# Second pass of a two-pass convolution block: x and out in groups of three and four chunks, each load behind its own store, and one addition for two tiles

**Profiler page.** How to read it: one execution, slowest core, us unless ns; L and a number is a source line. 1 busy time by engine, 2 the same in 40 slices (tenths; PEclk the granted TensorE clock), 3 DMA queues, 4 the chain that set the end, 5 groups by cost and what they waited for, 6 DMA issues and landing times.

```text
span 2715.1 us, 41236 instructions
## 1 busy us (share of the span) xinstructions
PE 2518.3 (93%) x13892; PEld 1360.1 (50%) x13892; DVE 2402.6 (88%) x4151; ACT 2221.5 (82%) x2722; POOL 1632.9 (60%) x740
## 2 busy tenths in 40 slices
PE   1999999999999999999998988899989988999888
PEld 0555555555555555555554444444444444444444
DVE  7898988989889898898957989999999999999897
ACT  4777777777777777778755999999999999999997
POOL 3666666676666767666653555555555555555554
PEclk9999999999999999999998999999999999999999
DMA  8999999999999999999992999999999999999997
GB/s 282 260 279 281 280 280 279 273 281 279 282 276 273 281 280 281 279 281 272 280 255 112 348 375 372 383 389 373 369 374 388 372 372 398 378 368 370 370 380 276
DMA packets 705696, 853.95 MB, mean 315 GB/s; under 512 B 472752, under 2 KB 560944, under 8 KB 705584
## 3 DMA queue, kind: packets, MB, share of 16 engines
q1 hardware_dynamic: 705584, 852.55, 96.2%
HBM read 470.81 MB, written 264.24 MB: 271 GB/s over the span
## 4 chain that ended last, share of the span: by engine, by line
PE 59%; ACT 18%; DMA 9%; DVE 5%; issue 5%; POOL 3%; SPq 1%; ACTq 0%; DVEq 0%
PE g_ps L1039 25%; PE y_ps L1025 9%; PE y_ps L1027 9%; PE y_ps L1026 9%; DMA xbuf<-x 9%; ACT arena L934 6%; ACT arena L915 4%; POOL arena L803 3%; ACT y_sb L950 2%; ACT y_ps L941 2%; DVE xbuf L704 2%; ACT g_ps L941 1%; ACT arena L929 1%; DVE arena L680 1%; PE g_ps L1025 1%
## 5 line engine op out<-in xcount | busy, mean ns | idle before, releaser
L1039 PE MATMUL g_ps<-arena 128*128 128x256 f16 (+2 forms) x4480 | 761.7, 321 | 0.6 <-DMA arena<-arena 0.6
L803 POOL TENSOR_TENSOR arena<-arena 128x896 f16<-128x896 f32 x160 | 410.3, 2564 | 545.9 <-DVE arena L680 545.9
L763 POOL TENSOR_TENSOR arena<-xbuf,arena 128x896 f16<-128x896 f32 x224 | 534.6, 2399 | 338.9 <-ACT arena L842 207.7
L1039 PEld LDWEIGHTS g_ps<-arena 128*128 128x128 f16 x4480 | 438.3, 98 | 323.3 <-issue 2.2
L827 ACT ACTIVATE xbuf<-xbuf,coef 128x448 f32<-128x448 f32 (+1 forms) x640 | 529.8, 899 | 0.0
L1025 PE MATMUL y_ps<-arena,d_hi 128*128 128x448 f16 x1408 | 502.2, 357 | 0.0
L1026 PE MATMUL y_ps<-arena,d_hi 128*128 128x448 f16 x1408 | 501.9, 356 | 0.0
L1027 PE MATMUL y_ps<-arena,d_lo 128*128 128x448 f16 x1408 | 501.7, 356 | 0.0
L418 DVE BATCH_NORM_STATS2 x_stats<-xbuf 128x6 f32<-128x448 f32 x896 | 488.2, 609 | 9.3 <-DMA xbuf<-x 9.2
L463 DVE TENSOR_TENSOR arena<-xbuf,arena 128x896 f16<-128x896 f32 (+1 forms) x160 | 317.8, 1986 | 63.9 <-DMA arena<-arena 58.4
L842 ACT CAST arena<-xbuf 128x1792 f16<-128x1792 f32 (+1 forms) x160 | 364.7, 2279 | 0.1
(11 more groups left out here) (123 smaller groups left out, 4609.2 us busy)
## 6 DMA issues: line engine op xcount, KB each, us to landing
xbuf<-x SPq DMA_DIRECT2D x154, 1792.0 KB, 12.7
out<-xbuf SPq DMA_DIRECT2D x96, 1792.0 KB, 10.1
xbuf<-x SPq DMA_DIRECT2D x140, 896.0 KB, 6.4
y_scratch<-y_sb SPq DMA_DIRECT2D x64, 896.0 KB, 5.9
y_sb<-y_scratch SPq DMA_DIRECT2D x32, 896.0 KB, 12.2
arena<-y_scratch SPq DMA_DIRECT2D x32, 896.0 KB, 13.8
out<-xbuf SPq DMA_DIRECT2D x32, 896.0 KB, 12.5
arena<-arena SPq DMA_TRANSPOSE x128, 9.6
```

Source lines behind the costliest of these rows:

```text
L763: last = p.tensor_tensor(at[:, 1, ct:ct + step], xbuf[:, h, ct:ct + step, unit_cols(u)], at[:, 0, ct:ct + step], ALU.subtract)
L803: p.tensor_tensor(split[:, (NF * j + r) % SPLITS, 1, CH:CT], g2[:, (NF * j + r) % 2, CH:], split[:, (NF * j + r) % SPLITS, 0, CH:CT], ALU. ...
L1039: return t.matmul(out, left, right, start=start, stop=False, skip_group_check=True)
```

**Starting point.**

- median of three runs: 2717.36 us
- the profiled execution: 2717.03 us, span 2715.1 us
- TensorE (matmul) busy: 2518.3 us, 93%
- VectorE busy: 2402.6 us, 88%
- ScalarE busy: 2221.5 us, 82%
- GpSimd busy: 1632.9 us, 60%
- DMA queue 1, share of 16 engines: 96.2%
- DMA, mean over the span: 315 GB/s
- chain that ended last: PE 59%, ACT 18%, DMA 9%, DVE 5%

**Reference program.**

```python
g = group_norm(x, groups=32)                       # per image and group of 16 channels, no affine part
kernel = conv[:, 0, 0][arange(512)[None, :] + arange(512)[:, None]]   # 512 x 512, W[o, i] = taps[o + i]
y = einsum('bchw,oc->bohw', g, kernel)             # a 1x1 convolution
y = (y - mean(y, (0, 2, 3))) * rsqrt(var(y, (0, 2, 3)) + 1e-5) * gamma + beta   # batch norm over all images
out = x + relu(y)
```

**Patch.** Three things differ in the second pass. The fourteen chunks of a pair travel in four groups, (0, 1, 2), (3, 4, 5, 6), (7, 8, 9) and (10, 11, 12, 13), where they travelled in eight trips of one or two. With `TRIP_LAG = 0`, SyncE stores a group, asks for y of its spilled chunks, waits until that store has landed, and loads the group's x for the next pair before it goes on to the next group. The eight PSUM banks are one tensor, in the same order of use, so that VectorE adds x to the two tiles of a row in one operation of 2 x 448 elements; the semaphore `added` counts rows instead of tiles. The first pass does the same as before.

```diff
--- before.py
+++ after.py
@@ -18,8 +18,8 @@
 W_MAX = 1024.0
 SPILLED = (5, 6, 12, 13)
 KEPT = ((1, 2), (1, 2))
-TRIPS = ((0, 1), (5, 6), (2, 3), (4,), (7,), (8, 9), (12, 13), (10, 11))
-TRIP_LAG = 2
+TRIPS = ((0, 1, 2), (3, 4, 5, 6), (7, 8, 9), (10, 11, 12, 13))
+TRIP_LAG = 0
 RELU_AT = (((0, 0), (0, 1)), ((0, 2), (0, 3)), ((1, 0), (1, 1)), ((1, 2), (1, 3)), ((2, 0), (2, 1)), ((2, 2), (2, 3)),
            ((3, 0),), ((3, 1), (3, 2)), ((3, 3),), ())
 ADD_AT = {2: 0, 4: 1, 6: 2, 9: 3}
@@ -63,7 +63,7 @@
     assert CT == 4 and FORMED[:2] == [0, 1] and len(RELU_AT) == NF
     TRIP_OF = {l: trip for trip, ls in enumerate(TRIPS) for l in ls}
     RESULTS = [(len(TRIPS) - 1, -1)] + [(trip, 0) for trip in range(len(TRIPS) - 1)]
-    assert sorted(TRIP_OF) == list(range(U)) and TRIPS[-1] == tuple(FORMED[-2:])
+    assert sorted(TRIP_OF) == list(range(U)) and set(FORMED[-2:]) <= set(TRIPS[-1])
     assert all(ls[0] // NCH == ls[-1] // NCH for ls in TRIPS)
 
     pairs = "(j h) (t p) s -> j h p t s"
@@ -148,11 +148,12 @@
         b_t = sb("b_t", [P, CT])
         bn_a = sb("bn_a", [P, CT])
         bn_b = sb("bn_b", [P, CT])
-        grams = [ctx.enter_context(nc.psum_tensor(f"g_ps{i}", [P, 512], F32)) for i in range(3)]
-        banks = [ctx.enter_context(nc.psum_tensor(f"y_ps{i}", [P, 512], F32)) for i in range(CT)]
-        stat_ps = ctx.enter_context(nc.psum_tensor("stat_ps", [P, 512], F32))
-
-        banks2 = [grams[1], banks[0], grams[2], banks[1], grams[0], banks[2], stat_ps, banks[3]]
+        ps_all = ctx.enter_context(nc.psum_tensor("ps_all", [P, NBANK2, 512], F32))
+
+        banks2 = [ps_all[:, i, :] for i in range(NBANK2)]
+        grams = [banks2[4], banks2[0], banks2[2]]
+        banks = [banks2[1], banks2[3], banks2[5], banks2[7]]
+        stat_ps = banks2[6]
         V_BANK = [0, 1, 2, 0]
         V_BEFORE = [(2, 3), (4, 1)]
 
@@ -362,9 +363,9 @@
                 k, offset = RESULTS[q]
                 for l in TRIPS[k]:
                     if l in SPILLED:
-                        sp.wait_ge(added_spill, NSP * j + SPILLED.index(l) + 1)
+                        sp.wait_ge(added_spill, NSP * (j + offset) + SPILLED.index(l) + 1)
                     else:
-                        sp.wait_ge(added, CT * (NF * (j + offset) + FORMED.index(l) + 1))
+                        sp.wait_ge(added, CH * (NF * (j + offset) + FORMED.index(l) + 1))
                 there, here = trip(out_v, j + offset, k)
                 sp.dma_start(there, here).then_inc(out_done[k], 16)
 
@@ -380,8 +381,8 @@
                         continue
                     store_out(j, q)
                     for l in TRIPS[RESULTS[q][0]]:
-                        if l in SPILLED and not last:
-                            load_y(j + 1, SPILLED.index(l))
+                        if l in SPILLED and not (last and RESULTS[q][1] == 0):
+                            load_y(j + RESULTS[q][1] + 1, SPILLED.index(l))
                     if q >= TRIP_LAG and not (first and q == TRIP_LAG):
                         k, offset = RESULTS[q - TRIP_LAG]
                         if not (last and offset == 0):
@@ -683,17 +684,17 @@
             def seed2(j, r, row, early):
 
                 if not early:
-                    dve.wait_ge(added, CT * (NF * j + r - 2) + 2 * row + 2)
+                    dve.wait_ge(added, CH * (NF * j + r - 2) + row + 1)
                 dve.wait_ge(both2_done, CH * (NF * j + r) + row + 1)
                 v.tensor_copy(bank2(NF * j + r, 2 * row + 1)[:, 0:N], bank2(NF * j + r, 2 * row)[:, 0:N]).then_inc(seeded2, 1)
 
             def add_formed(j, r, row):
 
-                l = FORMED[r]
-                for place in range(2 * row, 2 * row + 2):
-                    xk = xbuf[:, l // NCH, ORDER[place], cols(l % NCH)]
-                    dve.wait_ge(relu_ready, CT * (NF * j + r) + place + 1)
-                    v.tensor_tensor(xk, bank2(NF * j + r, place)[:, 0:N], xk, ALU.add).then_inc(added, 1)
+                l, n = FORMED[r], NF * j + r
+                at = (CT * n + 2 * row) % NBANK2
+                xk = xbuf[:, l // NCH, row::CH, cols(l % NCH)]
+                dve.wait_ge(relu_ready, CT * n + 2 * row + 2)
+                v.tensor_tensor(xk, ps_all[:, at:at + 2, 0:N], xk, ALU.add).then_inc(added, 1)
 
             def add_spilled(j, l):
 
@@ -1077,7 +1078,7 @@
                 if row == 0:
                     pe.wait_ge(sum_lo2_ready, n + 1)
                 if not (first and r < 2):
-                    pe.wait_ge(added, CT * (n - 2) + 2 * row + 1)
+                    pe.wait_ge(added, CH * (n - 2) + row + 1)
                 else:
                     pe.wait_ge(v_used, V_BEFORE[r][row])
                 form_half(bank2(NF * j + r, 2 * row)[:, 0:N], split[:, (NF * j + r) % SPLITS], "both", row).then_inc(both2_done, 1)
```

**Forecast.** The prediction saw little slack in any engine in the second pass, least in the DMA engines (29.5 MB and 78.3 us per pair). It summed 2717 - 32 + 4 = 2689, say 2690 us, range 2660 to 2730.

**Effect.** Change in run time: +0.62%.

After the change the kernel takes 2734.63 us (median of four, 2731.65 to 2737.08) where the kernel before took 2717.28 us in the same comparison: the ratio is 1.0062, with a 95% interval of 1.005 to 1.0074. It is slower, by about 17 us. The profiled executions have spans of 2731.3 and 2715.1 us, 16.2 us apart.

The account below looks back on a forecast made before the run.

Parts of the forecast that it names:

- the price of a hand-over at which the DMA queue runs dry: Second pass, behind the two groups without spilled chunks: the load waits for its store's landing, estimated 2.5 us each.
- what the larger groups bring: Second pass: no single-chunk transfers of x left, so 29.5 MB at 420 GB/s take 70 us a pair.
- the size of the break: Second pass, two hand-overs per pair with no y load queued: 2.5 us each, giving 75 to 76 us a pair.
- the sum: Second pass: 2.0 us a pair over 16 pairs, 32 us less.
- strongest counter-case: Queue empty 5 us at both unfilled hand-overs: 80 us a pair, x late, near 2748 us; slower had chance 0.25.
- whether x would come in time: Second pass: x still comes about two chunks before it is needed, so its waits stay off the path.
- the joint addition: VectorE in the second pass: two tiles in about 1.1 us instead of 616 + 617 ns, about 0.25 us less per chunk.
- the new pace: Second pass: transfers, and the engines too, come down to some 75 to 76 us a pair, from 78.3 us.
- The tail: After the last addition: the last store carries four chunks instead of two, 1.8 MB more, 4 us more.

**Why the prediction was wrong.**

The forecast was 2690 us (2660 to 2730), faster at 0.64; measured were 2734.63 us, slower by 0.62%. The step that failed is the price of a hand-over at which the DMA queue runs dry: 2.5 us was put down, about 4 us were measured.

**The main cause.** With the change, SyncE may load a group's x only when that group's store has landed, and it issues nothing else meanwhile. Twice in every pair of images (behind the stores of chunks 0 to 2 and 7 to 9) nothing is queued behind the store, and the DMA runs dry at the hand-over: in slices of 2 us the rate goes 427, 293, 16, 137, 417 GB/s. Each dry hand-over costs about 4 us. In three kernels with the same bytes in the second pass and two, four and six dry hand-overs per pair, a pair took 78.96, 85.35 and 95.46 us: 3.2 us for each in the first step, 5.1 in the second, which also went from four large groups to eight small trips. With the eight trips of before kept, and only each load moved up to its own store's landing, the kernel went from 2716.73 to 2953.96 us (ratios to the kernel before of 0.9992 and 1.0867).

So with the large groups the transfers alone need about 79 us per pair, more than the 78.13 us that a pair took before: in the run where nothing waited for y any more a pair still took 78.96 us, and the time from a load of four chunks to the next load was the same whether the store between them went out 0.5 us behind the first (20.5 us) or 2.5 to 5.4 us (20.4 us, in the change's kernel), so a late addition there cost nothing. The pair takes 79.26 us after the change, and fourteen pairs at 1.13 us more are 15.8 of the 16.2 us between the two profiled executions.

**Right as a rate, not shown as a reason: what the larger groups bring.** It was said that without the single-chunk transfers and their short pieces the rate would hold 420 GB/s outside the breaks, so that a pair's 29.5 MB are 70 us. After the change the slices between the breaks read 410 to 437 GB/s, apart from short dips behind each break (306, 383; 387, 284). But the dips of the kernel before (242, 301, 254 and 45 GB/s) were read as the single-chunk transfers, and for three of the four that is not so. The packets of a single chunk are the ones of 1.8 KB. These are the slices from 2016, 2068, 2026 and 2074 us in its trace (the third is 4 us long, the others 2 us):

```profile
DMA packets 388, 0.77 MB, mean 383 GB/s; under 512 B 15, under 2 KB 370, under 8 KB 388
DMA packets 409, 0.82 MB, mean 411 GB/s; under 512 B 16, under 2 KB 343, under 8 KB 409
DMA packets 351, 1.21 MB, mean 303 GB/s; under 512 B 16, under 2 KB 16, under 8 KB 350
DMA packets 31, 0.09 MB, mean 45 GB/s; under 512 B 6, under 2 KB 6, under 8 KB 31
```

The first two slices are mostly short pieces (370 of 388 and 343 of 409 packets under 2 KB) and move 383 and 411 GB/s; the last two have next to none (16 and 6) and move 303 and 45. The one at 254 (2032 us) has none either; only the one at 242 (2004 us) has them. At 303 and 45 the queue had run low or dry because the next store waited for an addition. The store is issued as the addition in front of it ends:

```profile
2026.92 0.62 DVE L696 TENSOR_TENSOR xbuf<-y_ps,xbuf 128x448 f32<-128x448 f32 x1
2027.61 0.38 SPq L369 DMA_DIRECT2D out<-xbuf  x1
2075.08 0.61 DVE L696 TENSOR_TENSOR xbuf<-y_ps,xbuf 128x448 f32<-128x448 f32 x1
2075.76 0.38 SPq L369 DMA_DIRECT2D out<-xbuf  x1
```

So the engines, and not only the DMA, set the pace of the kernel before in these places, and the rows give no sign that longer pieces alone would have won much.

**Wrong: the size of the break.** The prediction put the two uncovered hand-overs at 2.5 us each, so 75 to 76 us per pair. No row stood behind the 2.5 us. They are about 4 us each by the periods above (4.1 by the slope, (78.96 - 70) / 2 = 4.5 against plain transfer). That term decides the sign. With 2 x 2.5 us the loop is 75 us and under the pace of before; with 2 x 4 to 4.5 us it is 78 to 79 us, at it or over it. (From 78.3 us to 75 to 76 us would be a gain of 2.3 to 3.3 us per pair; the sum took 2.0, without a reason given.) The size can be read at one break of the change's kernel, in slices of 0.4 us from 2045 us:

```profile
GB/s 417 417 417 430 430 430 430 417 403 202 27 47 0 0 0 0 188 81 202 309 390 430 417 430 430 430 430 403 417 430 363 349 296 215 228 242 385 390 439 408
```

The rate leaves 400 GB/s at 2048.6 us, the landing is seen by SyncE at 2050.45, and 400 GB/s are back at 2053.4. So 1.85 us of the break lie ahead of the landing, and 2.95 us between the next issue and full flow. Against 425 GB/s, 3.4 us of transfer are lost; a further dip (215 to 296) follows some 4 us later, worth 0.8 us. The prediction's strongest counter-case, an empty queue of 5 us each and 2748 us, had the right limit, the loop of transfers; the size lay between the two, and it was y that came late and not x.

The Trainium skill, page "DMA: Bandwidth & Descriptors", section "Anatomy of one DMA — SWDGE (gpsimd) path", puts the fixed part of a transfer issued by GpSimd near 2.0 us and most of it into the receipt of the last write, which must arrive before the semaphore counts. The trace, in which SyncE issues the transfers, agrees that a store is reported well after its traffic thins out (1.85 us above). For the whole hand-over from SyncE the measurement decides: about 4 us, as the next load's start is in it as well.

**Missed: y of chunk 12 comes late.** The prediction asked whether x would come in time and found that it would, and ScalarE no longer waited for it. It did not follow y. In the kernel with the change, y of chunk 12 is asked for behind a load of 2.7 MB and a store of 3.7 MB and lands 21 us later, and ScalarE stood for it once per pair, 41.3 us in 900. But this is the smaller part. With the use of y put one step later that wait was gone, and the time was still 2728.13 us (ratio 1.0036, 1.0023 to 1.0048), 78.96 us per pair: SyncE stood at the landings for 797.6 of 900 us, and for the additions only 27. The 3.4 us per pair of waiting were worth 0.3 us, because the loop of transfers stood right behind them: the late y was a mark of that loop more than a cause.

**Right as a duration, wrong as a gain: the joint addition.** It takes 1084 ns (1.1 us was forecast) for two of 616 ns. It was counted as bringing the engines down to the new pace. Alone, with the trips of before, it gave 2716.73 us (ratio 0.9992, 0.9982 to 1.0002), no difference beyond the interval, and VectorE waited the difference away in front of ScalarE. With the groups alone and two additions the kernel took 2738.27 us, not to be told apart from the change as a whole.

**The end.** The tail was put at 4 us for two more chunks in the last store; it grew by 2.4 us. That term had the right sign, and changed little.

**What stays open.** A single 0.9 MB load of y behind a store did not shorten the break, though at 420 GB/s it is 2.2 us of work: one behind each of four stores gave 85.35 us per pair, where two behind two of them gave 78.96 us. In slices of 0.4 us, the rate in that kernel stood at 18 to 54 GB/s from 2027.2 to 2029.6 us, across the landing at 2028.63:

```profile
GB/s 430 376 484 358 502 358 504 341 484 376 484 376 323 54 18 36 18 36 18 287 54 108 376 340 448 358 466 343 466 376 466 399 466 340 466 376 466 323 430 269
```

Spread over 16 engines, 430 GB/s are 27 each, so about one engine's worth of work was still moving, as if one had fallen behind while the others had finished both the store and the y; which engine, the rows do not tell. The Trainium skill, page "DMA: Bandwidth & Descriptors", section "Why a DMA increments its semaphore by 16 and not by 1", has only the full count, from all the engines, as the sign that the data have landed, which fits a landing set by the slowest engine. Why one should be slower was not tried. Nor was a kernel with the large groups and no dry hand-over measured: with each load put off until the next group had been stored, x came late and the kernel took 3058.5 us. That the dry hand-overs cost is shown by adding them, not by taking them away. What set the pace of the kernel before as a whole is not settled either.

**What to carry to other kernels.**

When a load may start only after its own store has landed, count the hand-overs that have nothing queued behind them, and price each from a trace, about 4 us here, before counting what longer pieces bring. The kernel before, with shorter pieces and a queue that was seldom empty, moved 377 GB/s over the 900 us, and the long pieces with two dry hand-overs per pair 371. And when a transfer order changes, follow every tensor that shares the queue: here the x stayed on time and y did not, and taking the visible wait away gave back only a tenth of its length, since the next limit stood directly behind it.

**What the runs showed of the hardware.**

- A dry hand-over on the SyncE queue, store to HBM, landing, next load, costs about 4 us of transfer (78.96, 85.35, 95.46 us per pair with two, four, six of them; 3.2 us each in the first step, 5.1 in the second, where the trips were smaller as well).
- 0.9 MB queued behind a store left the break as it was; 1.8 MB closed it.
- Mixed loads and stores with pieces of three and four chunks (5.4 and 7.2 KB) ran at 410 to 437 GB/s. Slices of the kernel before in which most packets were of 1.8 KB ran at 383 and 411 GB/s. After the change the rate falls to about half for some 2 us (215 to 296 GB/s), about 4 us after a load that follows a break has reached full flow; whether this is the change from load to store was not tried.
- One VectorE addition over two PSUM banks and two tiles of x (2 x 448 f32) takes 1084 ns, against 2 x 616 ns.
